# Rotated and swapped rows of two heads in one product, rows without rotation laid by transfers

## The diff under test

The weights of both heads are laid out as 128 columns: for each head 32 rotated ones and 32 swapped ones. One product for the queries (or keys) of a token group then gives all four sets of rows. VectorE multiplies them by one table `turn` into `ra`, and, in two instructions of 32 partitions, multiplies the swapped rows by the sine and writes them to the partitions of the rotated rows in `rb`; GpSimd adds in two instructions of 32 partitions. The 8 rows without rotation are made once for all 16 heads (`qd`, `kd`), copied out by ScalarE, and for each pair four transfers lay them into `qT` and `kT`. The row of ones in `kT` is filled once, and ScalarE clears the row of the maxima in `qT` for the next pair at step 1 of a pair. The products of the next pair stand at 8 of the 36 steps, where 16 halves stood before.

```diff
@@ -122,13 +123,9 @@
     inv2 = (1.0 / 10000.0 ** (np.arange(0, RD, 2, dtype=f) / RD)).astype(f)
     fr2 = np.outer(t, inv2).astype(f)
     e2 = np.concatenate([fr2, fr2], -1)
-    ac, as_ = np.zeros((P, T)), np.zeros((P, T))
     sg2 = np.concatenate([-np.ones(RD // 2), np.ones(RD // 2)])
-    for h in range(2):
-        ac[64 * h:64 * h + RD] = np.cos(e2).T
-        ac[64 * h + RD:64 * h + QS] = 1.0
-        as_[64 * h:64 * h + RD] = (np.sin(e2) * sg2).T
-    out = dict(ident=np.eye(P), wc=wc, ws=ws, carry=carry, wmask=wmask, causal=causal, ac=ac, as_=as_)
+    turn = np.concatenate([np.cos(e2).T, (np.sin(e2) * sg2).T] * 2)
+    out = dict(ident=np.eye(P), wc=wc, ws=ws, carry=carry, wmask=wmask, causal=causal, turn=turn)
...
-        wa = {"q": sb("wa_q", [QR, HEADS + 4, QS]), "qr": sb("wa_qr", [QR, HEADS + 4, QS]), "k": sb("wa_k", [P, HEADS + 4, QS]),
-              "kr": sb("wa_kr", [P, HEADS + 4, QS]), "kc": sb("wa_kc", [KR + 1, HEADS + 4, QS])}
-        ws = {n: sb("ws_" + n, [t.shape[0], 2, 64]) for n, t in wa.items()}
+
+        wr = {"q": sb("wr_q", [QR, PAIRS + 2, P]), "k": sb("wr_k", [P, PAIRS + 2, P])}
+        ws = {n: sb("ws_" + n, [t.shape[0], P]) for n, t in wr.items()}
+        wl_qd = sb("wl_qd", [QR, P])
+        wl_kd = sb("wl_kd", [KR, P])
+        qd = sb("qd", [P, T])
+        kd = sb("kd", [P, T])
         mean_kv = sb("mean_kv", [KR, KR])
-        kvc = sb("kvc", [KR + 1, T])
+        kvc = sb("kvc", [KR, T])
         qc = sb("qc", [QR, T])
         lms = sb("lms", [P, GT // P])
         lrs = sb("lrs", [P, GT // P])
-        ac = sb("ac", [P, T])
-        as_ = sb("as_", [P, T])
+        turn = sb("turn", [P, T])
...
-        TURN = {4: (0, 2), 19: (0, 3), 22: (1, 0), 29: (1, 1)}
-        SUM = {6: 0, 13: 1, 24: 2}
+        TURN = {5: (0, 2), 19: (0, 3), 22: (1, 0), 29: (1, 1)}
+        SUM = {7: 0, 13: 1, 25: 2}
...
         def rope_at(t):
-            return (t // 4, "a" if t % 4 == 0 else "b") if t % 2 == 0 and t < 4 * NR else None
+            return t // 4 if t % 4 == 0 and t < 4 * NR else None
 
         @block.sync
         def _(sp):
@@ -996,24 +996,31 @@
                 sp.dma_start(g_kv[:, :], i["L0_attn_g_kv"].rearrange("(p a) -> p a", a=1)).then_inc(z["wl_in"], 16)
             sp.dma_start(wl_v[:, :], i["L0_attn_W_vdec"]).then_inc(z["wl_in"], 16)
             sp.dma_start(wl_o[:, :], i["L0_attn_W_o"]).then_inc(z["wl_in"], 16)
-            sp.dma_start(ac[:, :], c["ac"]).then_inc(z["wl_in"], 16)
-            sp.dma_start(as_[:, :], c["as_"]).then_inc(z["wl_in"], 16)
-            sp.wait_ge(z["wl_zero"], len(wa))
+            sp.dma_start(wl_qd[:, :], i["L0_attn_W_qdec"]).then_inc(z["wl_in"], 16)
+            sp.dma_start(wl_kd[:, :], i["L0_attn_W_kdec"]).then_inc(z["wl_in"], 16)
+            sp.dma_start(turn[:, :], c["turn"]).then_inc(z["wl_in"], 16)
...
             for n, name in (("q", "L0_attn_W_qrope"), ("k", "L0_attn_W_krope")):
...
-                sp.dma_start(wa[n][0:src.shape[0], 0:HEADS, RD + 1:QS], src).then_inc(z["wl_in"], 16)
+                src = i[name].rearrange("p (a h d) -> p a h d", h=2, d=RD)
+                for h in range(2):
+                    sp.dma_start(wr[n][:, 0:PAIRS, 64 * h:64 * h + RD], src[:, :, h, :]).then_inc(z["wl_in"], 16)
+                    for lo in (0, hf):
+                        at = 64 * h + RD + lo
+                        sp.dma_start(wr[n][:, 0:PAIRS, at:at + hf], src[:, :, h, hf - lo:RD - lo]).then_inc(z["wl_in"], 16)
+
+            sp.wait_ge(z["qd_copied"], G)
+            sp.wait_ge(z["kd_copied"], G)
+            for pair in range(PAIRS + 1):
+                if pair >= 2:
+                    sp.wait_ge(z["t_ready"], (pair - 1) * NI)
+                for src, dst in ((qd, qT), (kd, kT)):
+                    for h in range(2):
+                        sp.dma_start(dst[64 * h + RD + 1:64 * h + QS, pair % 2, :], src[(2 * pair + h) % HEADS * CD:((2 * pair + h) % HEADS + 1) * CD, :]).then_inc(z[f"qk_rows_{pair % 2}"], 16)
...
-            fills = [(t[:, :, :], 0.0) for t in wa.values()] + [(mean_kv[:, :], 1.0 / KR)] + [(t[:, :, :], 0.0) for t in ws.values()]
-            fills += [(vall[:, :, :, :], 1.0), (wa["kc"][KR:KR + 1, :, RD:RD + 1], 1.0), (kvc[KR:KR + 1, :], 1.0),
-                      (vp[:, :, :, :, :], 0.0), (rpm[:, :, :, :, :], -3.0e38)]
+            fills = [(t[:, PAIRS:PAIRS + 2, :], 0.0) for t in wr.values()] + [(mean_kv[:, :], 1.0 / KR)]
+            fills += [(kT[:, :, :], 1.0), (qT[:, :, :], 0.0), (vall[:, :, :, :], 1.0), (vp[:, :, :, :, :], 0.0), (rpm[:, :, :, :, :], -3.0e38)]
...
             def pair_weights(pair):
-                for m, n in enumerate(wa):
-                    copy_on_pool(nc, ws[n][:, :, 0:QS], wa[n][:, bass.ds(pair * 2, 2), :],
-                                 zeros[0:wa[n].shape[0], 0:2 * QS].rearrange("p (h d) -> p h d", h=2)).then_inc(z["ws_ready"], 1)
+                for m, n in enumerate(wr):
+                    copy_on_pool(nc, ws[n][:, :], wr[n][:, bass.ds(pair, 1), :].rearrange("p a c -> p (a c)"),
+                                 zeros[0:wr[n].shape[0], :]).then_inc(z["ws_ready"], 1)
                     pool.wait_ge(z["ws_ready"], pair * WS + (m + 1))
 
             def pair_values(pair, b):
                 for h in range(2):
                     nc.gpsimd.tensor_tensor(vp[:, b, h, :, 0:VW], vall[:, :, bass.ds(pair * 2 + h, 1), :].rearrange("p t a d -> p t (a d)"),
                                             zeros[:, 0:VW].unsqueeze(1).to_broadcast([P, TILES, VW]), ALU.add).then_inc(z["vp_ready"], 1)
+                    pool.wait_ge(z["vp_ready"], pair * VS + h + 1)
 
             def turned(pair, b, j):
                 w, n = rope_items[j]
                 dst = qT if w == "q" else kT
-                pool.wait_ge(z["ra_ready"], pair * NR + (j + 1))
-                pool.wait_ge(z["rb_ready"], pair * NR + (j + 1))
-                nc.gpsimd.tensor_tensor(dst[:, b, n * GT:(n + 1) * GT], ra[:, j % 2, :], rb[:, j % 2, :], ALU.add).then_inc(z["roped"], 1)
+                pool.wait_ge(z["rb_ready"], 2 * (pair * NR + (j + 1)))
+                for h in range(2):
+                    rows = slice(64 * h, 64 * h + RD)
+                    nc.gpsimd.tensor_tensor(dst[rows, b, n * GT:(n + 1) * GT], ra[rows, j % 2, :], rb[rows, j % 2, :], ALU.add).then_inc(z["roped"], 1)
...
             for n in range(G):
+                cols = slice(n * GT, (n + 1) * GT)
                 pe.wait_ge(z["lat_kv"], n + 1)
+                pe.wait_ge(z["lat_q"], n + 1)
+                if n >= 1:
+                    pe.wait_ge(z["qd_copied"], n)
+                    pe.wait_ge(z["kd_copied"], n)
+                pe.matmul(ps[:, 3, :], wl_qd[:, :], qc[:, cols], start=True, stop=True).then_inc(z["qd_mm"], 1)
+                pe.matmul(ps[:, 6, :], wl_kd[:, :], kvc[:, cols], start=True, stop=True).then_inc(z["kd_mm"], 1)
...
-            def rope(pair, j, half):
+            def rope(pair, j):
                 w, n = rope_items[j]
-                cols = slice(1 + n * GT, 1 + (n + 1) * GT)
-                flat = lambda t: t[:, :, :].rearrange("p h d -> p (h d)")
-                if half == "a":
-                    if j == 0:
-                        pe.wait_ge(z["ws_ready"], (pair + 1) * WS)
-                    if w == "q":
-                        mm = pe.matmul(ps[:, 7, :], flat(ws["q"]), qc[:, n * GT:(n + 1) * GT], start=True, stop=True)
-                    else:
-                        pe.matmul(ps[:, 7, :], flat(ws["k"]), x_a[:, cols], start=True, stop=False)
-                        mm = pe.matmul(ps[:, 7, :], flat(ws["kc"]), kvc[:, n * GT:(n + 1) * GT], start=False, stop=True)
-                    mm.then_inc(z["a_ready"], 1)
-                else:
-                    if w == "q":
-                        mm = pe.matmul(ps[:, 7, :], flat(ws["qr"]), qc[:, n * GT:(n + 1) * GT], start=True, stop=True)
-                    else:
-                        mm = pe.matmul(ps[:, 7, :], flat(ws["kr"]), x_a[:, cols], start=True, stop=True)
-                    mm.then_inc(z["b_ready"], 1)
+                if j == 0:
+                    pe.wait_ge(z["ws_ready"], (pair + 1) * WS)
+                src = qc[:, n * GT:(n + 1) * GT] if w == "q" else x_a[:, 1 + n * GT:1 + (n + 1) * GT]
+                pe.matmul(ps[:, 7, :], ws[w][:, :], src, start=True, stop=True).then_inc(z["a_ready"], 1)
...
-            def scores(pair, b, y):
+            def scores(pair, b, y, twos):
                 g, kind = s_items[y][0:2]
                 if y == first[g]:
-                    pe.wait_ge(z["roped"], pair * NR + 2 * (g + 1))
+                    pe.wait_ge(z["roped"], pair * 2 * NR + 4 * (g + 1))
+                if y == 0:
+                    pe.wait_ge(z[f"qk_rows_{b}"], 64 * (twos + 1))
+                    if not isinstance(pair, int):
+                        pe.wait_ge(z["rows_cleared"], 2 * pair)
                 if not isinstance(pair, int) or y >= 1:
```

(72 more changed lines are left out.)

## What the kernel has to compute

```python
kv_c = x @ W_kv                                   # (2048, 32)
kv_c = kv_c * rsqrt(mean(kv_c * kv_c) + EPS) * g_kv
q_c = x @ W_q                                     # (2048, 64)
k_content = heads(kv_c @ W_kdec, 8)
v = heads(kv_c @ W_vdec, 8)
q_content = heads(q_c @ W_qdec, 8)
k_rope = apply_rope(heads(x @ W_krope, 32), cos, sin)
q_rope = apply_rope(heads(q_c @ W_qrope, 32), cos, sin)
q = concat([q_content, q_rope]); k = concat([k_content, k_rope])
scores = where(causal, q @ k.T * scale, -inf)
out = softmax(scores) @ v @ W_o                   # 16 heads
# apply_rope(x) = x * cos + concat([-x2, x1]) * sin, x1 and x2 the halves of x
```

## Where the time went without the edit

| what | value |
|---|---|
| time, median of 3 runs | 5512.19 us (5452.62 to 5550.69) |
| time of the profiled execution | 5483.86 us |
| span of the profiled execution | 5481.7 us |
| TensorE busy over the span | 5159.2 us (94%) |
| VectorE busy | 3782.6 us (69%) |
| ScalarE busy | 3553.5 us (65%) |
| GpSimd busy | 3509.2 us (64%) |
| mean granted clock of TensorE | 0.931 of full speed |

### Profiler output for the unedited kernel

One profiled execution on the slowest core, in us unless ns is written; L12 is line 12 of the kernel. 1 busy time (PEld: TensorE's weight loads), 2 busy tenths in 40 slices (PEclk: granted clock), 3 DMA queues, 4 the chain that ended last, 5 costly groups with the idle time before them and its releaser, 6 DMA issues. The chain is left out here.

```text
span 5481.7 us, 143773 instructions
## 1 busy us (share of the span) xinstructions
PE 5159.2 (94%) x46548; PEld 3167.1 (58%) x46548; DVE 3782.6 (69%) x8327; ACT 3553.5 (65%) x10714; POOL 3509.2 (64%) x4464
## 2 busy tenths in 40 slices
PE   7999999999999985899999999799999999999998
PEld 4666666666666652343434443466666666666665
DVE  5888888787887851343434444588888878888785
ACT  4888888888888850022222222488888888888885
POOL 6988888888888842000000000698888888888884
PEclk9999999999999985587978998799999999999998
DMA  2121221212212101000000000212222121221211
GB/s 73 46 60 48 55 54 45 59 49 57 52 49 60 45 24 23 0 1 1 1 1 1 1 1 1 62 46 57 51 54 57 43 60 48 56 52 45 61 47 34
DMA packets 297779, 216.59 MB, mean 40 GB/s; under 512 B 83196, under 2 KB 294680, under 8 KB 296216
## 3 DMA queue, kind: packets, MB, share of 16 engines
q1 hardware_dynamic: 296984, 206.69, 14.9%
HBM read 41.87 MB, written 1.05 MB: 8 GB/s over the span
## 5 line engine op out<-in xcount | busy, mean ns | idle before, releaser
L545 POOL TENSOR_TENSOR inv<-ssm,neg_half 128x8 f32<-128x8 f32 x768 | 1361.5, 1773 | 121.2 <-DVE ssm L864 55.9
L559 POOL TENSOR_TENSOR rot<-t 128x256 f32<-128x256 f32 x1536 | 1123.9, 751 | 334.4 <-DVE t L853 265.2
L736 ACT ACTIVATE prob<-ps,nmx,inv 128x96 f32<-128x96 f32 x3072 | 1286.1, 434 | 52.4 <-DVE nmx L850 42.9
L632 PE MATMUL ps<-w_qkv,xs 128*128 128x512 f32 x1536 | 875.0, 652 | 59.7 <-issue 30.0
L1293 ACT ACTIVATE ptl<-ps_l 128x1024 f32<-128x1024 f32 (+1 forms) x288 | 281.1, 976 | 946.6 <-PE ps_l L1168 713.4
L839 DVE TENSOR_REDUCE mx<-ps 128x4 f32<-128x384 f32 x768 | 424.9, 553 | 385.8 <-PE ps L659 382.4
L736 ACT ACTIVATION_READ_ACCUMULATOR prob<-ps,nmx,inv 128x1 f32 x3072 | 632.9, 206 | 0.0
L823 DVE TENSOR_TENSOR t<-ps,tab_s 128x256 f32<-128x256 f32 x1536 | 573.8, 413 | 37.4 <-issue 30.6
L729 ACT COPY vt<-ps 128x256 f32<-128x256 f32 x768 | 285.9, 372 | 471.5 <-PE ps L670 459.4
L831 DVE TENSOR_TENSOR prob<-prob,rec 128x384 f32<-128x384 f32 x768 | 557.6, 726 | 26.3
L720 ACT ACTIVATE sq<-ps 128x512 f32<-128x512 f32 x768 | 472.1, 615 | 112.8 <-PE ps L632 112.0
(11 more groups left out here) (201 smaller groups left out, 8641.7 us busy)
## 6 DMA issues: line engine op xcount, KB each, us to landing
vs<-vt SPq DMA_DIRECT2D x768, 96.0 KB, 2.2
vs<-vt SPq DMA_DIRECT2D x768, 64.0 KB, 2.0
vs<-vt SPq DMA_DIRECT2D x768, 32.0 KB, 1.8
xs<-x_a SPq DMA_DIRECT2D x384, 32.0 KB, 1.9
w_qkv<-in_L_ffn_Wqkv SPq DMA_DIRECT2D x48, 256.0 KB, 3.8
w_qkv<-in_L_ffn_Wqkv SPq DMA_DIRECT2D x48, 128.0 KB, 2.9
w_o<-in_L_ffn_Wo SPq DMA_DIRECT2D x12, 512.0 KB, 4.4
w<-in_L_ffn_W SPq DMA_DIRECT2D x12, 341.0 KB
```

Of the source, the lines that this page charges most:

```text
L545: nc.gpsimd.tensor_tensor(inv[:, n % 4], ssm[:, n % 2], neg_half[:, 0:2 * HU], ALU.pow).then_inc(z["inv_ready"], 1)
L559: nc.gpsimd.tensor_tensor(rot[:, n % 4, half[w]], t1[:, n % 2, half[w]], t2[:, n % 2, half[w]], ALU.add).then_inc(z["rotated_" + w], 1)
L632: pe.matmul(ps[:, j % 2, :], xs[:, j // UT % 2, :], w_qkv[:, 0:2, u * 256:(u + 1) * 256], start=True, stop=True).then_inc(z["qk_ready"], 1)
L736: e = nc.scalar.activation(prob[:, n % 2, h, :], scores[:, h % 2, h // 2, :], ACT.Exp, scale=inv[:, n % 4, h:h + 1], bias=nmx[:, n % 2, h: ...
```

## On the chip

The edit saved 3.2% of the run time.

The changed kernel took 5315.55 us (median of 4 runs, 5310.58 to 5320.51), the kernel before 5488.22 us (median of 4 runs, 5452.62 to 5550.69). The ratio is 0.9681, with a 95% interval of 0.9643 to 0.9719: 173 us faster. The runs of the kernel before are scattered over 98 us, those of the changed kernel over 10 us.

What follows compares the result with a forecast made beforehand. TensorE was taken to set the pace in the latent attention. The terms -124 - 10 + 28 gave about -105 us, 5512 to 5407; with part lost again to the clock, 5425 us, between 5340 and 5535.

Steps and rivals of the forecast that it cites:

- Twelve products fewer in each pair, 124 us, nearly all on TensorE's path: Latent attention's steady walk: 12 products removed for each of eight pairs, 96 x 1.29 = 124 us, nearly all on TensorE's path.
- Ten us gained ahead of the walk: Before the walk: the first pair loses 12 more products, eight products and their copies are added; 10 us gained.
- 28 us of new waiting on VectorE and for ScalarE's clearing: In each pair: 2 us new waiting from VectorE's added instructions, 1.5 us for ScalarE clearing rows at step 1; 28 us in all.
- the next maxima queueing behind VectorE's added work: VectorE in each pair: maxima (1.23 us) queue behind eight added instructions (5.5 us); 2 us a pair of new waiting.
- Part of the gain lost again to the clock: Whole kernel: part of the 105 us gain lost again to TensorE's clock, so 5425 us instead of 5407.
- a clock that falls more often, 5650 us: Pairs: one more 60 us clock fall in each costs about 30 us, 240 in all; 5650 us; chance 0.08 for over 2% slower.
- the stretch that was busy 11.45 us of 15: Latent attention: TensorE's clock falls to 1.2 of 2.4 GHz right behind a stretch busy only 11.45 us of 15.

## Looking back

### Why the prediction was wrong

The prediction gave 5425 us, between 5340 and 5535; 5315.55 us was measured. **The main cause of the measured gain is a part of the diff that it gave no term: the turned maxima and the first and third sums stand one step later, off the steps that make a product in the same PSUM bank. With these two lines changed alone, the kernel before took 5346.6 us, 134 us less.** With the two lines put back as they were, the changed kernel took 5403.6 us, 88 us more.

Of the 109 us between forecast and measurement, 24 us are the starting value (5512.19 us, where four runs gave 5488.22 us) and 85 us the gain: 87 us forecast (about 105 less some lost to the clock), 173 us measured. Without the moved places the change gained 83 us, close to the 87 us. That closeness is in part luck, as the terms of the forecast were not each right.

In what follows the walk is the loop over the eight pairs of heads, with 36 steps for a pair, and the full-clock time of a pair is the sum of the quickest times of its four quarters. The turned maxima are 16 short instructions of TensorE that write one row each, the sums 8 short ones of 18 columns.

- *The missing term: the moved places, priced at nothing.* In the walk of the kernel before they are worth 126 us (1164.0 to 1037.6 us). 26 us of it are waits: at three steps of each pair TensorE no longer stops for about 0.8 us behind a product until VectorE has read the bank. With these waits put back alone, and the places still moved, the kernel took 5375.2 us and a pair at full clock 123.8 us, as before. The other 100 us are time at the lower clock, which the waits alone did not bring back (clock 0.94 in that walk). In the kernel before, twelve falls of the clock stand inside the pairs, each less than 3 us behind such a wait and the first of the short instructions of the maxima or a sum; with the places moved none stands there.
- *Twelve products fewer in each pair, 124 us, nearly all on TensorE's path.* Too large. Made again in the changed kernel, twelve products of 512 columns a pair brought it from 5315.6 to 5389.6 us, 78 us in the walk (0.81 us each, where 1.29 us was charged). The price was the time of a product at the mean clock of the kernel before, 0.84, and each was counted in full. At full clock one product follows another after 1.06 us, and TensorE's idle time shrank by 10 us when they were made again, so some of each stood in time that it would have waited. The sign was not safe either: the kernel before with these columns cut away and all else kept took 5547.5 us, slower than 5481.1 us.
- *Ten us gained ahead of the walk.* Right: about 9 us, 21 us in the first pair's products and 2 us in loading, less 15 us for the products of the unrotated rows and the norms.
- *28 us of new waiting on VectorE and for ScalarE's clearing.* Too small. The changed kernel with the products made again and the kernel before with only the places moved have as many products on TensorE and the same places; the walk took 1079.1 us in the one and 1037.6 us in the other, 41.5 us more, for the added instructions of VectorE, GpSimd and ScalarE, the joint slots and the transfers together. 34 us of it are there at full clock (124.8 against 120.5 us a pair). The mechanism named, the next maxima queueing behind VectorE's added work, is there: once in each pair TensorE waits 1.20 us for VectorE's maxima in the changed kernel, and 0.68 us at the same place in the kernel with only the places moved. The clearing is no part that shows (5317.4 us without it, 5315.6 with it). The transfers were not tried alone.
- *Part of the gain lost again to the clock, and as the other side a clock that falls more often, 5650 us.* The mechanism is real, the sign of the balance was wrong. Fewer columns alone did bring the granted clock in the walk from 0.84 to 0.73. But the moved places brought it from 0.84 to 0.93, and the whole change to 0.91. The prediction looked for falls only at the end of a pair, where they stayed, and took the fall to come behind the stretch that was busy 11.45 us of 15; but in that same stretch the clock is already 0.64, so it fell inside it. It missed the falls inside a pair, behind the turned maxima of step 4 and the sums of steps 6 and 24.

In the walk the three steps from one kernel to the next are -126.5 us (places), +41.5 us (what the change adds) and -78.3 us (products), -163.3 us in all. They follow on one another, so their sum is the whole by construction, and another order gives other shares: in the changed kernel the places are worth 87 us of the walk, not 126.

What stays open: the three places were not moved one by one. In the trace of the kernel before, the lower clock behind step 4 lasted 61 us, behind step 6 102 us, behind step 24 31 us. What exactly the clock answers to is open too. Neither the wait nor the short instructions brought it down alone at these steps; but both together left it up at steps 4 and 6 in one pair of the kernel before, and at step 22 (a wait of 0.92 us) in the kernel with the waits put back alone; and in the changed kernel a wait of 1.20 us ahead of a block of 512 columns stood right before four of its falls.

The Trainium skill, in "TensorE: Matmul & The Clock Gate", section "A second HAM failure mode: psum-queue depth-cycling", tells of a kernel in which short idle times of TensorE between groups of matmuls, as it goes round its PSUM banks, made the clock swing between its two levels. This case's traces agree as far as idle times of 0.78 to 0.86 us stood ahead of the twelve falls inside the pairs; that the same 0.86 us ahead of blocks of 512 columns brought no fall is what the kernel with the waits put back alone adds.

### What to carry to other kernels

When a diff moves small work by one step in a schedule, price it as carefully as the large work that it removes: ask which buffer the step shares with the one ahead of it, and who must have read it. Read the granted clock in stretches of 2 or 3 us, not of 15, and look at what TensorE did just ahead of each fall; split the time of a loop into its quickest passes and the rest before any product is priced at a mean clock. Here work taken off TensorE was a gain only where the clock held.

### What the runs showed of the hardware

Cutting twelve products of 512 columns to 4 columns in each pair, in the kernel before, with every wait and instruction kept, made it about 1% slower (ratio 1.0107, 1.0033 to 1.0181), as TensorE's granted clock in the walk fell from 0.84 to 0.73. Stops of 0.78 to 0.86 us stood ahead of twelve falls of the clock where 16 instructions of one row or 8 of 18 columns followed them, and ahead of none where blocks of 512 columns did (stops of 0.86 and 0.92 us); a stop of 1.20 us ahead of such a block stood right before four falls of the changed kernel and brought none in its four other pairs, and a stop of 0.92 us ahead of 16 instructions of one row brought none in the kernel with only the places moved. An instruction of VectorE over 32 partitions took as long as one over 128 (689 and 692 ns for 512 columns), so the split in two doubled that work. And the scatter of a kernel's time can itself be a sign of the clock: the kernel before ranged over 5441 to 5551 us in all its runs (5463.8 us at a mean clock of 0.936, 5543.6 us at 0.916), the one with only the places moved over 5342 to 5361 us.
